# Depthwise-pair convolution read as 512-channel strips on eight 64x32 TensorE tiles, with 21 residual places

### What is the reference?

```python
x = conv_general_dilated(sx, w_down, window_strides=(2, 2), padding=((1, 1), (1, 1)), feature_group_count=256)
                                        # 512 x 128 x 128 -> 256 x 64 x 64, two inputs to an output, 9 taps
xs = (x[0] - mn) / (mx - mn);  labels = kmeans(xs, 8 clusters, 10 iterations)      # points are channels
v5 = mean of the channels of each cluster;  mu, var = gmm_fit(v5, 2 parts, 10 iterations)
y = sigmoid(sum(mu ordered by var * w_conv));  gate = y[:, cluster of channel]
out0 = bilinear_up_x2(repeat((gate + 1) * x, 2, axis=1) * w_up) + sx
# layer 1: the mean of out0 over the pixels through two small products, clipped, gives a shift for each channel
out = out0 + relu6(bn(w_fuse @ relu6(w_guide @ mean(out0))))
```

### What does the change do?

Four changes that go together. A strip (now a "set") is 512 channels x 16 rows, 4 MB, in a ring of three; it is read by eight transfers, each of 64 partitions. A unit, one tap, is eight matmuls of 64 rows x 32 columns; the two row halves write to different banks, so a set fills two banks, and two sets alternate between two such bank pairs. GpSimd adds no taps; in the reference image ScalarE multiplies one tap and VectorE adds three, in the own image TensorE takes all nine taps, but for the last two sets, where VectorE multiplies one and adds two. The sum over the inputs is all taken from the strips, the last set's within the first mixture step. There are 21 places for residuals, freed one by one, and the 11 others are loaded together after the 14th store. Small tables come in two transfers.

```diff
+KT = 4
+R2, Q = 2, 64
+J = Q // 2
+SETS = 2 * S
-ADDED_TAPS = ((1, 2), (2, 1), (2, 2), (0, 2), (0, 0))
-GRAM_UNITS, KM_FIRST, KM_UNITS = 1, 3, 3
-GRAM_TAPS, KM_TAPS = 4, 2
-REF_SHARE = (3, 4, 3, 4, 3, 4, 3, 3, 3, 3, 3, 3, 3, 4, 3, 4)
-OWN_SHARE = (0, 4, 0, 4, 0, 4, 4, 0, 4, 4, 4, 3, 4, 3, 3, 4)
-REF_POOL = (2, 0, 0, 0, 2, 1, 2, 1, 2, 2, 2, 1, 2, 1, 2, 1)
-OWN_POOL = (0, 0, 0, 0, 0, 0, 0, 0, 0, 0, 1, 2, 1, 2, 2, 1)
+PIECES = tuple((g, 0, CR) for g in range(SETS))
+ALL = len(PIECES)
+REF = sum(g < S for g, _, _ in PIECES)
+OWN = ALL - REF
+PRODUCT_TAP = (1, 1)
+ADDED_TAPS = ((1, 2), (2, 1), (2, 2))
+PE_ORDER = ((0, 1), (0, 2), (0, 0), (1, 0), (2, 0), (1, 1), (1, 2), (2, 1), (2, 2))
+SHARE = (3,) * REF + (0,) * (OWN - 2) + (2, 2)
+KM_FIRST, KM_UNITS = 3, 3
...
-XBUF = 5
-XIN = 2 * (XR + 1) * W
-SUMMED = 9
-SLOTS = 2 * SUMMED + 1
+XBUF = 3
+XIN = KT * (XR + 1) * W
+SLOTS = 21
+RELOAD = 14
...
-        strips = [x.rearrange("(t i c) (s r) w -> t c i s (r w)", t=TILES, i=2, r=XR) for x in (x_ref, x_own)]
+        sets = [x.rearrange("(r k q) (s h) w -> s k r q (h w)", r=R2, k=KT, h=XR) for x in (x_ref, x_own)]
...
         def _(sp):
+            def load_piece(u):
+                g, a, b = PIECES[u]
+                if g >= XBUF and a == 0:
+                    sp.wait_ge(conv_ps, LAST_OF[g - XBUF] + 1)
                     sp.wait_ge(halo, g - XBUF + 1)
+                    if g - XBUF >= S:
+                        sp.wait_ge(sums_done, LAST_OF[g - XBUF] - REF + 1)
+                for k in range(KT):
+                    for r in range(R2):
+                        rows_ = xin[g % XBUF][Q * r:Q * (r + 1), k, 2 * a + 1:2 * b + 1, :]
+                        sp.dma_start(rows_.rearrange("c r w -> c (r w)"),
+                                     sets[g // S][g % S, k, r, :, 2 * a * W:2 * b * W]) \
+                            .then_inc(x_tail[k] if a > 0 else x_in[g % XBUF][k], 16)
...
             for r in range(SLOTS):
-                if r == EARLY_SLOT:
-                    sp.wait_ge(sums_done, STEPS)
-                    sp.wait_ge(km_done, 1)
-                    sp.wait_ge(conv_ps, BOTH)
+                free_place(r)
                 load_residual(*outputs[r])
             for q in range(2 * STEPS):
                 store(*outputs[q])
-                n = q - 2 + SLOTS
-                if q >= 2 and n < 2 * STEPS:
-                    sp.wait_ge(stored[n % SLOTS], 16 * slot_dmas(*outputs[n - SLOTS]))
-                    load_residual(*outputs[n])
+                if q == RELOAD - 1:
+                    for n in range(SLOTS, 2 * STEPS):
+                        sp.wait_ge(stored[n % SLOTS], 16 * slot_dmas(*outputs[n - SLOTS]))
+                        load_residual(*outputs[n])
...
         def _(act):
+            def sum_inputs(u):
+                g, a, b = PIECES[u]
+                for k in range(KT):
+                    arrived(act, u, k)
+                    act.activation(junk[:, 0:2 * (b - a) * W],
+                                   xin[g % XBUF][:, k, 2 * a + 1:2 * b + 1, :].rearrange("c r w -> c (r w)"),
+                                   ACT.Copy, accum_out=xsum[:, k, u - REF:u - REF + 1])
+                    act.drain()
+                act.drain().then_inc(sums_done, 1)
...
-                if e < SUMMED:
-                    sum_residual(e)
+                if e == 0:
+                    sum_inputs(ALL - 1)
...
         def _(pe):
+            def tile_sum(u, r, k):
+                return conv_sum(u, r)[J * k:J * (k + 1)].rearrange("c (r w) -> c r w", w=WC)
...
-                for i in range(2):
...
-                    dst = half(g, i)
-                    mm = pe.matmul(dst[:, :, 1:] if kx == 0 else dst, taps[:, 2 * t + i, tap, :],
-                                   tap_input(g, i, ky, kx), start=n == 0, stop=last)
+                for k in range(KT):
+                    if n == 0:
+                        arrived(pe, u, k)
+                    for r in range(R2):
+                        dst = tile_sum(u, r, k)
+                        mm = pe.matmul(dst[:, :, 1:] if kx == 0 else dst, taps[Q * r:Q * (r + 1), k, 3 * ky + kx, :],
+                                       tap_input(u, k, ky, kx)[Q * r:Q * (r + 1)], start=n == 0, stop=last)
+            def sum_unit(u):
+                pe.wait_ge(tap_done, taps_before(u + 1))
+                for k in range(KT):
+                    for r in range(R2):
+                        mm = pe.matmul(conv_sum(u, r)[J * k:J * (k + 1)], cst[Q * r:Q * (r + 1), C_SEL:C_SEL + J],
+                                       summed(u, k)[Q * r:Q * (r + 1)], start=False, stop=True)
+                mm.then_inc(conv_ps, 1)
...
             def reference_image():
+                for u in range(REF):
+                    n = len(pe_taps(u))
+                    conv_unit(u, 0)
...
+                    if u > 0:
+                        sum_unit(u - 1)
+                        steps_ = len(chunks_of(u - 1)) // 2 + 1
...
+                    for m in range(1, n):
+                        conv_unit(u, m)
+                        if m - 2 in range(steps_):
+                            gram_step_of(u - 1, m - 2)
+                sum_unit(REF - 1)
+                for n in range(len(chunks_of(REF - 1)) // 2 + 1):
+                    gram_step_of(REF - 1, n)
...
         def _(dve):
+            def added_taps(u):
+                for pair in ((0, 1), (2, 3)):
+                    if u >= REF:
+                        for k in pair:
+                            own_product(u, k)
+                    for n in range(SHARE[u]):
+                        for k in pair:
+                            added_tap(u, n, k)
```

More of the change, by code:

```diff
@@ L64 @@
 WARM_GATES = 3, 3, 3
-C_ID, C_U, C_COEF = 0, 128, 256
+C_SEL = 0
+C_WD = C_SEL + J
+C_BN = C_WD + 9 * KT
+C_WC = C_BN + 4 * 2 * TILES
+C_WU = C_WC + N * N
+C_FIRST = C_WU + 2 * TILES
+C_ID = C_FIRST
+C_U = C_ID + P
+C_COEF = C_U + W
 C_SEED = C_COEF + H
@@ L168, in build, with ring @@
         slots = sb("slots", [P, (SLOTS - 1) * SLOT])
-        above = [(SLOTS - 1) * SLOT]
+        low_end = [0]
         def early(size):
[L172 to L179, removed]
+            low_end[0] += size
+            return slots[:, low_end[0] - size:low_end[0]]
+        def ring(at):
+            return slots[:, at:at + XIN].rearrange("p (k r w) -> p k r w", k=KT, w=W)
+        early_sizes = 3 * XIN + 2 * KT * CN + KT * 9 * J + 2 * TILES * CN + 2 * TILES * P \
+            + 2 * TILES * TILES * P + P + 3 * TILES * P + TILES * TILES * P
+        early((SLOTS - 1) * SLOT - early_sizes)
+        ring_at = [0, 0, 0]
+        ring_at[1] = low_end[0]
+        early(XIN)
         xT = early(2 * TILES * P).rearrange("p (h c) -> p h c", h=2)
@@ L185, in build @@
         gsum = early(TILES * TILES * P).rearrange("p (a c) -> p a c", a=TILES)
+        ring_at[2] = low_end[0]
+        early(XIN)
+        late_tables = low_end[0]
+        taps = early(KT * 9 * J).rearrange("p (k n g) -> p k n g", k=KT, g=J)
+        acc = early(2 * KT * CN).rearrange("p (a k n) -> p a k n", a=2, k=KT)
+        xp = early(2 * TILES * CN).rearrange("p (a t n) -> p a t n", a=2, t=TILES)
+        ring_at[0] = low_end[0]
+        early(XIN)
+        xin = [ring(at) for at in ring_at]
         junk = xp[:, :, :, :].rearrange("p a t n -> p (a t n)")
-        assert above[0] >= 0
-        EARLY_SLOT = above[0] // SLOT
+        assert low_end[0] == (SLOTS - 1) * SLOT
         interp = sb("interp", [P, XR, W])
@@ L293, in build @@
         weights_in = sem("weights_in")
-        taps_ready = [sem(f"taps_ready{t}") for t in range(TILES)]
+        taps_ready = sem("taps_ready")
         pads_ready = sem("pads_ready")
@@ L297, in build @@
         bn_root = sem("bn_root")
-        x_in = [sem(f"x_in{r}") for r in range(XBUF)]
+        x_in = [[sem(f"x_in{r}_{k}") for k in range(KT)] for r in range(XBUF)]
+        x_tail = [sem(f"x_tail{k}") for k in range(KT)]
         halo = sem("halo")
@@ L366, in build @@
         params = sem("params")
-        assert EM_ITERS > SUMMED and min(SUMMED_FROM) > 0
-        TABLE_DMAS, SETUP_DMAS, WEIGHT_DMAS = 2, 5, 3
-        strips = [x.rearrange("(t i c) (s r) w -> t c i s (r w)", t=TILES, i=2, r=XR) for x in (x_ref, x_own)]
+        TABLE_DMAS, SETUP_DMAS, WEIGHT_DMAS = 1, 1, 3
+        sets = [x.rearrange("(r k q) (s h) w -> s k r q (h w)", r=R2, k=KT, h=XR) for x in (x_ref, x_own)]
         xv = x_own.rearrange("(t c i) h w -> t c i (h w)", t=TILES, i=2)
         ov = out.rearrange("(t c i) h w -> t c i (h w)", t=TILES, i=2)
-        def place(step):
-            return step // STEPS, step // 2 % S, step % 2
@@ L378, in out_place @@
         def out_place(o):
             return S - 1 - o // TILES, o % TILES
[L382 to L398, removed]
@@ L417, in conv_strip, with shared_before @@
[L417 to L436, removed]
+        def shared_before(u):
+            return sum(SHARE[v] > 0 for v in range(u))
```

(257 more changed lines are left out.)

395 lines of the change are left out of this document (122 added, 273 removed).

### What does the profiler show before the change?

How to read it: one execution, slowest core, us unless ns; L and a number is a source line. 1 busy time by engine, 2 the same in 40 slices (tenths; PEclk the granted TensorE clock), 3 DMA queues, 4 the chain that set the end, 5 groups by cost and what they waited for, 6 DMA issues and landing times.

```text
span 489.1 us, 6038 instructions; the slowest of 8 cores (479.0 to 489.1 us)
## 1 busy us (share of the span) xinstructions
PE 371.3 (76%) x1906; PEld 227.7 (47%) x1906; DVE 316.1 (65%) x846; ACT 273.1 (56%) x400; POOL 118.6 (24%) x119
## 2 busy tenths in 40 slices
PE   0767999989889999998989999999777777740000
PEld 0212544434534545332238888888666665630000
DVE  2667988878678888988755554346777777752000
ACT  4444688776448273477815666332777778851000
POOL 0403368666000000017860000000333333300000
PEclk9978999999989999999999999787999999995555
DMA  7999999999936372999729999301899999999995
GB/s 194 316 335 322 339 330 341 321 340 325 345 141 224 122 281 98 311 317 337 269 100 300 336 345 341 129 0 49 318 324 314 316 318 328 346 350 353 350 372 212
DMA packets 20543, 135.85 MB, mean 278 GB/s; under 512 B 2464, under 2 KB 3744, under 8 KB 5152
## 3 DMA queue, kind: packets, MB, share of 16 engines
q1 hardware_dynamic: 20512, 135.47, 81.6%
HBM read 101.91 MB, written 33.55 MB: 277 GB/s over the span
## 4 chain that ended last, share of the span: by engine, by line
PE 37%; DMA 30%; DVE 9%; ACT 7%; SPq 4%; issue 3%; ACTq 2%; POOL 0%; DVEq 0%; POOLq 0%
DMA out<-slots 15%; PE ps L811 10%; PE ps L860 8%; DMA slots<-x_own 6%; DMA bnp<-bn 5%; DMA slots<-x_ref 4%; PE ps L932 3%; PE ps L964 3%; SPq L492 2%; DVE ps L1162 2%; PE ps L891 2%; PE ps L1059 2%; PE ps L905 2%; DVE slots L1162 2%; PE ps L804 2%
## 5 line engine op out<-in xcount | busy, mean ns | idle before, releaser
L811 PE MATMUL ps<-slots 128*64 128x504 f32 (+1 forms) x528 | 138.3, 651 | 18.3 <-DMA slots<-x_ref 14.3
L1162 DVE SCALAR_TENSOR_TENSOR ps<-slots,wd,ps 128x512 f32<-128x512 f32 x116 | 78.7, 750 | 33.5 <-ACT ps L626 32.4
L1502 DVE SCALAR_TENSOR_TENSOR slots<-ps,scale,slots 128x1024 f32<-128x1024 f32 x62 | 76.8, 1279 | 25.1 <-PE ps L1059 18.9
L572 POOL TENSOR_TENSOR slots<-slots 128x504 f32<-128x504 f32 (+1 forms) x60 | 74.9, 1278 | 47.0 <-ACT slots L646 31.6
L1059 PE MATMUL ps<-interp,pairs 128*128 128x256 f32 x256 | 61.4, 393 | 25.0 <-DVE slots L1502 25.0
L811 PEld LDWEIGHTS ps<-slots 128*64 128x64 f32 x528 | 37.2, 141 | 89.7 <-issue 85.9
L748 ACT ACTIVATE slots<-slots,shift 128x2048 f32<-128x2048 f32 x31 | 62.1, 2003 | 16.5 <-DVE slots L1502 10.8
L1059 PEld LDWEIGHTS ps<-interp,pairs 128*128 128x128 f32 x256 | 48.9, 196 | 34.3 <-issue 27.9
L588 POOL TENSOR_TENSOR interp<-cst 128x1024 f32<-128x1024 f32 x16 | 30.0, 1897 | 141.9 <-PE ps L1059 141.7
L626 ACT ACTIVATE ps<-slots,wd 128x512 f32<-128x512 f32 x48 | 33.0, 718 | 34.6 <-DMA slots<-x_ref 27.0
L860 PE MATMUL ps<-conv,cst 128*128 128x256 f32 x168 | 45.9, 420 | 0.0
(11 more groups left out here) (208 smaller groups left out, 412.2 us busy)
## 6 DMA issues: line engine op xcount, KB each, us to landing
slots<-x_ref SPq DMA_DIRECT2D x16, 2048.0 KB, 19.1
slots<-x_own SPq DMA_DIRECT2D x16, 2048.0 KB, 12.3
slots<-x_own SPq DMA_DIRECT2D x27, 1024.0 KB, 19.4
out<-slots SPq DMA_DIRECT2D x27, 1024.0 KB, 22.3
slots<-x_own SPq DMA_DIRECT2D x4, 960.0 KB, 9.4
out<-slots SPq DMA_DIRECT2D x4, 960.0 KB, 4.7
late_slot<-x_own SPq DMA_DIRECT2D x1, 1024.0 KB, 5.0
out<-late_slot SPq DMA_DIRECT2D x1, 1024.0 KB, 24.6
```

Source lines behind the costliest of these rows:

```text
L572: pool.tensor_tensor(dst, of, dst, ALU.add).then_inc(pool_tap_done, 1)
L811: mm = pe.matmul(dst[:, :, 1:] if kx == 0 else dst, taps[:, 2 * t + i, tap, :], tap_input(g, i, ky, kx), start=n == 0, stop=last)
L1162: dve.scalar_tensor_tensor(dst, tap_input(g, i, ky, kx), wd[:, 2 * t + i, k:k + 1], so_far, ALU.mult, ALU.add).then_inc(tap_done, 1)
L1502: m = dve.scalar_tensor_tensor(dst, up[:, at], scale[:, 2 * t + i:2 * t + i + 1], dst, ALU.mult, ALU.add)
```

### How fast was the old version?

| | before |
|---|---|
| time, median of 3 | 492.05 us |
| the profiled execution's span (slowest core, core 5) | 489.1 us |
| spans of the 8 cores | 479.0 to 489.1 us |
| busy: TensorE, weight loads | 371.3 us (76%), 227.7 us |
| busy: VectorE, ScalarE, GpSimd | 316.1, 273.1, 118.6 us |
| data moved | 135.85 MB, 278 GB/s over the span |

### Faster or slower?

New time over old: 1.092, so slower.

The changed kernel takes 536.5 us (median of 4, 533.3 to 544.5) against 491.9 us (median of 4, 488.3 to 494.4): a ratio of 1.092, 95% interval 1.083 to 1.101. The profiled execution's span is 535.7 us against 489.1. TensorE is busy 386.2 us (was 371.3), VectorE 264.0 (316.1), ScalarE 212.5 (273.1), GpSimd 41.3 (118.6); the bytes are the same within 0.1%, 135.98 MB. In some executions, whatever the kernel, the cores of one die show a lower granted clock and the time is longer (the 554.1 us further down is one); the ratios and intervals leave such executions out.

The account below looks back on a forecast made before the run. Reference transfers, then TensorE through the own convolution, then a serial mixture fit and the stores were taken as bounds; 30 us saved by the own convolution's end, minus 3, plus 6 in the output, made 492 into 459 us, range 443 to 508.

Parts of the forecast that it names:

- its first one: Reference image: its transfers set the pace at 334 GB/s, so a set of 4.19 MB costs 12.6 us in either kernel.
- TensorE's shadow: K-means to the end of the own convolution: TensorE sets the pace and transfers run hidden behind it at 203 GB/s.
- eight tiles behave as two did: Convolution: a unit, one tap, still costs about 1.0 us on eight tiles but gives 512 channels, not 256.
- The rival that the prediction named: Convolution: only about four of eight tiles run at once, a unit costs 1.7 us, kernel about 520 us; 0.22 for slower.
- The reference image was to be done 11 us earlier: Reference image: last set lands near 108 us; taps, summing, evacuation, transposes and products end it near 122, against 133.
- The own convolution was to end 30 us earlier: After k-means: 32 units remain, 32 us, ending near 221 against 251, the reference image's 11 us included.
- The sum of the inputs that moved into the first mixture step: First mixture step: a sum of inputs of about 8 us may cost 3 us.
- The output was given 6 us: Output: 11 places are loaded again in place of 13, two of 1.05 MB fewer, saving 6 us.
- the 33 us of the forecast: Whole kernel: total saving, 30 - 3 + 6 = 33 us, taking 492 to 459 us.

Follow-up runs that it names:

- the 554.1 us further down: One of four executions of the changed kernel with lower halves issued by SyncE, upper halves by ScalarE on its own queue; median 514.3 us against 488.9.

### Why was the prediction wrong?

The prediction was 459 us, faster; measured were 536.5 us, 9.2% slower. **The step that failed is its first one**: that transfers move 334 GB/s, "so a set of 4.19 MB costs 12.6 us in either kernel". The figure was read from a row of 2 MB transfers of 128 partitions and carried over to transfers of 64. Those move 225 GB/s over the reference stage (220 to 228 in its windows of 40 us), 18.4 us for a set at 228. The reference image's 33.5 MB take 147 us at that rate and 100 us at 334; the difference is 47 us, and the k-means products, which follow the reference image, started 43.3 us later than before.

**The main cause of the measured outcome: every transfer of a set writes only the lower or only the upper 64 partitions.** With the halves joined into transfers of 128 partitions, which leaves the channels of a set in another order and is otherwise the changed kernel, it takes 471.1 us, 65 us less, and is 3.5% faster than the kernel before. Cutting those transfers by rows, so that there are again eight of 512 KB for a set, gives 474.6 us; transfers of 64 partitions that take every second partition, from the same addresses as in the changed kernel, give 472.6 us. So neither the number, nor the size, nor the count of 64, nor the place in memory is the cause, only which 64 partitions they are. That it is the half, and not that the 64 are neighbours, is not told apart by a run. The other way round, the kernel before with its strips read by halves falls from 331 to 216 GB/s and takes 571.5 us instead of 489.3.

The 65 us are lost in two places. With the halves joined, the k-means products start at 129.0 us instead of 176.3, 47 us sooner, and from there to the end of the own convolution it takes 109.0 us instead of 129.4, 20 us less, because the own image's sets are read in the same way. The prediction had these transfers wholly in TensorE's shadow; the changed kernel waits for one of them within k-means (28.8 us on the chain of waits) and for another in the own convolution, before the cluster means (L771) can go on:

```profile
260.94 29.98 DMA slots<-x_own
...
292.88 3.55 PE ps L771 x4
```

The Trainium skill has the rule ("SBUF — State Buffer", section "Door 1: The DMA port swizzle"): partitions 0 to 63 reach only 8 of the 16 ports that transfers write through, 64 to 127 only the other 8; its asymptote for 8 ports is about 218 GB/s. The runs agree in the main: 216 GB/s with 1 MB halves and full rate with every second partition, which by that table reaches all 16 ports. The 512 KB halves moved 225 GB/s over the stage and 232 from one later set to the next, a few per cent above that figure; there the measurement decides. No row of the profile names a port.

That eight tiles behave as two did, so that a unit still costs about 1.0 us, was right: three units of 24 matmuls took 2.86 us, as three units of six matmuls had. The rival that the prediction named, only four tiles at once and 520 us, did not happen; the time lay on its side for another reason. No rival asked whether the transfers, which the diff reshapes in plain view, keep their rate.

Three terms were mis-sized as well, which the kernel with joined halves shows by itself:

- The reference image was to be done 11 us earlier, near 122 us. There the k-means products start at 129.0 us against 133.0 before, 4 us earlier. The last set's data was there at 108.3 us as forecast, and VectorE's taps were done at 112.6, as forecast too. But TensorE still had the five units of that set and the summing and Gram products of the set before it in its queue, in program order, until 119.9 us; the forecast had put only VectorE's taps there. This costs the 7 us.
- The own convolution was to end 30 us earlier; it ended 14.7 us earlier (238.0 against 252.7). Seven of the missing 15 us are those of the reference image. The rest is above all the cluster means: the forecast put 32 units of TensorE, 32 us, behind k-means and nothing else. From 194.9 to 238.0 us the chain of waits of the kernel with joined halves has the units at 28.7 us and the products of the cluster means at 14.4. They also cost more than before. The same 32 records in both kernels, before (L852) and changed (L771), with busy us, mean ns | idle us:

```profile
L852 PE MATMUL ps<-conv,mean_w 128*32 128x512 f32 x32 | 6.1, 598 | 2.1 <-ACTq L698 2.1
```

```profile
L771 PE MATMUL ps<-conv,mean_w 128*32 128x512 f32 x32 | 16.9, 729 | 0.9 <-DVE pairs L1249 0.9
```

In the kernel before, successive mean products go to different quadrants of the array; in the changed one, those of a quadrant follow each other. That this is why 6.1 us of busy time became 16.9 (14.7 with the halves joined) was read from the code and the rows; no run tried it.

- The sum of the inputs that moved into the first mixture step was given 3 us. It stands on the chain of waits whole: four sums of 1.9 us on ScalarE, from 314.0 to 322.2 us in the changed kernel. From the end of the own convolution to the last products of the mixture fit that kernel takes 88.2 us (393.9 - 305.8) against 82.7, 5.5 us more; what made the rest of the fit shorter by some 3 us was not looked into.

The output was given 6 us for two residuals fewer, and from the last products of the fit to the end the changed kernel takes 141.8 us against 153.7, 12 us less (10.5 less with the halves joined). Which part of the other 6 belongs to the loads that were bundled behind the 14th store was not tried. By luck, this surplus covers a part of the three terms above: even at the full rate the 33 us of the forecast came out as 18 (471.1 us against 489.3).

### What carries over to other kernels?

A bandwidth read from a trace belongs to the shape of the transfers in that row. When a diff changes which partitions a transfer writes, its rate is the first term to doubt: at a full DMA share the rate itself (GB/s) must be read, since a share of 1.0 stood beside 216, 225, 255 and 335 GB/s here. If a layout wants two halves of the partitions filled with different data, let each transfer still span both halves, if need be by every second partition. The runs of the changed kernel that did so left the weights in their old order and so computed other values; a kernel that uses it must order its tables to match, and none was timed here.

### What did the runs show of the hardware that was not expected?

- Eight tiles of 64x32, in two row halves that write to different banks, run as fast per unit as two of 128x64: 24 matmuls of 504 or 512 columns in 2.86 us, where six of 128x64 took 2.86 us for half the channels.
- Issuing the two halves from two queues raised the rate only from 225 to 255 GB/s. In one queue, halves of 1 MB in the kernel before (216 GB/s) were slower than halves of 512 KB in the changed one (225); whether the size does it was not tried.
- Transfers of 128 partitions in twice the number, 512 KB with 4 KB runs in place of 1 MB with 8 KB runs, cost only 2% of the rate (328 against 335 GB/s).
- While TensorE waited for sets, the granted clock was 0.79 to 0.91 in the changed kernel's reference stage and 0.98 with the halves joined. At one place the rows show a price. Behind a wait of 30 us for a set (TensorE busy 2.4 of the 6 us from 285 us) the granted clock was 0.50, the lower of its two levels, 1.2 GHz, from 291 to 296.5 us, and four records of the cluster means took 3.55 us; with the halves joined, at a granted clock of 1.00, four such records took 1.83 us:

```profile
218.73 1.83 PE ps L770 x4
```

What the clock cost in all was not measured.
